# Graph network in float32: the preparation's transfers, buffers and table steps in another order

## The edit

The attributes `a_s` and the four small transfers into `w_node` are issued from ScalarE's queue in place of SyncE's, and SyncE issues its four loads of `xt` right behind the tiles' ends. `f0` has four buffers. On TensorE chunk 2 stands between the first two table steps, chunk 3 behind the second, and the rest follows the table steps: the turns of the source numbers behind chunk 8, those of `q` behind chunk 9, seven groups of `y` behind chunk 10, the other six and the turns of `rows` behind chunk 11, and chunks 12 and 13 last. VectorE copies the turned source numbers before it works out `q`; their store moves to SyncE's queue, as do constant stores ahead of the chunks' stores and the stores of `rows` ahead of the last chunk's.

```diff
@@ -127,7 +127,7 @@
         up1 = sb("up1", [P, P])
         wrap1 = sb("wrap1", [P, P])
         xt = sb("xt", [P, XT, CHF * P])
-        f0 = sb("f0", [P, 2, CHF, C])
+        f0 = sb("f0", [P, XT, CHF, C])
         a_s = sb("a_s", [P, NF])
         ps = pb("ps_prep", [P, 8, 512])
 
@@ -135,7 +135,7 @@
         weights = sem("p_weights")
         node_in = sem("p_node_in")
         xt_in = [sem(f"p_xt{i}") for i in range(XT)]
-        f0_out = [sem(f"p_f0{i}") for i in range(2)]
+        f0_out = [sem(f"p_f0{i}") for i in range(XT)]
         consts = sem("p_consts")
         dve = sem("p_dve")
         pool = sem("p_pool")
@@ -168,6 +168,7 @@
         by_tile = lambda t: t.rearrange("p (c e) -> p c e", e=P)
         dst_f, inside = work[:, 2, :], work[:, 3, :]
         step_of = q[0:NB, :]
+        SRC_AT, Q_AT, Y_AT, REST_AT = 8, 9, 10, 11
         FOUR = [(0, 4), (4, 8), (8, 12), (12, 13)]
         f0_v = g.f0.rearrange("(h p) w -> p h w", p=P)
         src, dst, prev = tl[:, :, 0:P], tl[:, :, P:2 * P], tl[:, :, 6 * P]
@@ -179,14 +180,9 @@
                 sp.dma_start(xt[:, c % XT, :], a["x_t"][:, c * CHF * P:(c + 1) * CHF * P]).then_inc(xt_in[c % XT], 16)
 
             sp.dma_start(ends, a["ends"].unsqueeze(0).broadcast_to([NB, 2, TILES])).then_inc(ends_in, 16)
-            load_xt(0)
-            sp.dma_start(a_s[:, :], a["a_in"]).then_inc(node_in, 16)
+            for c in range(XT):
+                load_xt(c)
             sp.wait_ge(w_ok, 1)
-            sp.dma_start(g.w_node[0:MUL, 0:MUL], a["w1_s"]).then_inc(node_in, 16)
-            for i in range(3):
-                sp.dma_start(g.w_node[MUL + i:P:3, MUL * (1 + i):MUL * (2 + i)], a["w1_v"]).then_inc(node_in, 16)
-            for c in range(1, XT):
-                load_xt(c)
             for q4 in range(4):
                 for h in range(2):
                     sp.dma_start(g.w_hidden[32 * q4 + 8 * h:32 * q4 + 8 * h + 8, HID * h:HID * h + HID],
@@ -202,22 +198,26 @@
             sp.dma_start(g.w_qvk[:, 2 * C:3 * C], a["wk"]).then_inc(weights, 16)
             sp.dma_start(g.b_scale[:, :], a["b_in"]).then_inc(weights, 16)
 
-            for c in range(NCHF):
-                sp.wait_ge(f0_ev, (c + 1) * CHF)
-                sp.dma_start(f0_v[:, CHF * c:CHF * c + CHF, :], f0[:, c % 2, :, :]).then_inc(f0_out[c % 2], 16)
-                if c + XT < NCHF:
-                    load_xt(c + XT)
             sp.wait_ge(fill_ok, 1)
             sp.dma_start(g.sums0[S * P:S * P + P, :], g.none0[:, :]).then_inc(stored, 16)
             sp.dma_start(g.sums1[S * P:S * P + P, :], g.none1[:, :]).then_inc(stored, 16)
             sp.dma_start(g.keep[0:1].unsqueeze(0), g.none0[0:1, 0:1]).then_inc(stored, 16)
-            sp.wait_ge(rows_kept, 1)
-            sp.dma_start(g.rows.rearrange("k (c p) -> c k p", p=P), rows_i[:, :, :]).then_inc(stored, 16)
-            sp.dma_start(g.chain_row.rearrange("(c p) -> c p", p=P), rows_f[:, 0, :]).then_inc(stored, 16)
-            sp.dma_start(g.keep[1:S + 1].rearrange("(c p) -> c p", p=P), rows_f[:, 1, :]).then_inc(stored, 16)
+            for c in range(NCHF):
+                if c == SRC_AT + 2:
+                    sp.wait_ge(src_kept, 1)
+                    sp.dma_start(g.src, src_i[:, :]).then_inc(stored, 16)
+                if c == NCHF - 1:
+                    sp.wait_ge(rows_kept, 1)
+                    sp.dma_start(g.rows.rearrange("k (c p) -> c k p", p=P), rows_i[:, :, :]).then_inc(stored, 16)
+                    sp.dma_start(g.chain_row.rearrange("(c p) -> c p", p=P), rows_f[:, 0, :]).then_inc(stored, 16)
+                    sp.dma_start(g.keep[1:S + 1].rearrange("(c p) -> c p", p=P), rows_f[:, 1, :]).then_inc(stored, 16)
+                sp.wait_ge(f0_ev, (c + 1) * CHF)
+                sp.dma_start(f0_v[:, CHF * c:CHF * c + CHF, :], f0[:, c % XT, :, :]).then_inc(f0_out[c % XT], 16)
+                if c + XT < NCHF:
+                    load_xt(c + XT)
             sp.wait_ge(stored, 16 * 7)
-            for i in range(2):
-                sp.wait_ge(f0_out[i], 16 * NCHF // 2)
+            for i in range(XT):
+                sp.wait_ge(f0_out[i], 16 * ((NCHF - 1 - i) // XT + 1))
 
         @block.gpsimd
         def _(gp):
@@ -322,18 +322,17 @@
             wide = lambda t: t.unsqueeze(2).broadcast_to([P, SC, P])
             v.tensor_copy(by_tile(src_f[:, :]), src).then_inc(src_ok, 1)
             link(v.tensor_copy(by_tile(dst_f), dst))
-            link(v.tensor_tensor(by_tile(q[:, :]), by_tile(dst_f), wide(base[:, :]), ALU.subtract))
-            link(v.tensor_scalar(inside, q[:, :], 0.0, None, ALU.is_ge))
-            link(v.scalar_tensor_tensor(inside, q[:, :], float(P - 1), inside, ALU.is_le, ALU.mult))
-            link(v.scalar_tensor_tensor(q[:, :], q[:, :], 1.0, inside, ALU.add, ALU.mult))
-            v.nop().then_inc(q_ok, 1)
             for lo, hi in FOUR:
                 v.wait_ge(dve_job, n + 1)
                 v.tensor_copy(src_i[:, lo * P:hi * P], ps[:, n % 2, 0:(hi - lo) * P]).then_inc(dve_took, 1)
                 n += 1
             v.wait_ge(dve_took, n)
             v.nop().then_inc(src_kept, 1)
-
+            link(v.tensor_tensor(by_tile(q[:, :]), by_tile(dst_f), wide(base[:, :]), ALU.subtract))
+            link(v.tensor_scalar(inside, q[:, :], 0.0, None, ALU.is_ge))
+            link(v.scalar_tensor_tensor(inside, q[:, :], float(P - 1), inside, ALU.is_le, ALU.mult))
+            link(v.scalar_tensor_tensor(q[:, :], q[:, :], 1.0, inside, ALU.add, ALU.mult))
+            v.nop().then_inc(q_ok, 1)
             first = by_tile(dst_f)[:, :, 0]
             link(v.tensor_copy(cont[:, 1, :], prev))
             link(v.tensor_tensor(cont[:, 0, :], cont[:, 1, :], first, ALU.is_equal))
@@ -379,22 +378,34 @@
 
         @block.scalar
         def _(act):
+            act.dma_start(a_s[:, :], a["a_in"]).then_inc(node_in, 16)
+            act.wait_ge(w_ok, 1)
+            act.dma_start(g.w_node[0:MUL, 0:MUL], a["w1_s"]).then_inc(node_in, 16)
+            for i in range(3):
+                act.dma_start(g.w_node[MUL + i:P:3, MUL * (1 + i):MUL * (2 + i)], a["w1_v"]).then_inc(node_in, 16)
             act.wait_ge(a_ok, 1)
-            for c in range(NCHF):
-                if c >= 2:
-                    act.wait_ge(f0_out[c % 2], 16 * (c // 2))
+
+            def f0_of(c):
+                if c >= XT:
+                    act.wait_ge(f0_out[c % XT], 16 * (c // XT))
                 for k in range(CHF):
                     b = CHF * c + k
                     act.wait_ge(f0_mm, b + 1)
-                    nc.scalar.activation(f0[:, c % 2, k, :], ps[:, 4 + b % 4, 0:C], ACT.Copy,
+                    nc.scalar.activation(f0[:, c % XT, k, :], ps[:, 4 + b % 4, 0:C], ACT.Copy,
                                          scale=a_s[:, b:b + 1]).then_inc(f0_ev, 1)
-            act.wait_ge(src_kept, 1)
-            act.dma_start(g.src, src_i[:, :]).then_inc(stored, 16)
-            for c in range(SC):
-                act.wait_ge(y_job, c + 1)
-                nc.scalar.activation(g.y[:, c * P:(c + 1) * P, :].rearrange("p s k -> p k s"),
-                                     ps[:, 2 + c % 2, :].rearrange("p (k s) -> p k s", k=4),
-                                     ACT.Copy).then_inc(y_took, 1)
+
+            def y_of(lo, hi):
+                for c in range(lo, hi):
+                    act.wait_ge(y_job, c + 1)
+                    nc.scalar.activation(g.y[:, c * P:(c + 1) * P, :].rearrange("p s k -> p k s"),
+                                         ps[:, 2 + c % 2, :].rearrange("p (k s) -> p k s", k=4),
+                                         ACT.Copy).then_inc(y_took, 1)
+            for c in range(NCHF):
+                f0_of(c)
+                if c == Y_AT:
+                    y_of(0, 7)
+                if c == REST_AT:
+                    y_of(7, SC)
 
         @block.tensor
         def _(pe):
@@ -412,6 +423,15 @@
                     nc.tensor.matmul(ps[:, 4 + b % 4, 0:C], xt[:, c % XT, k * P:(k + 1) * P], g.w_node[:, :],
                                      start=True, stop=True).then_inc(f0_mm, 1)
 
+            def y_of(lo, hi):
+                for c in range(lo, hi):
+                    if c >= 2:
+                        pe.wait_ge(y_took, c - 1)
+                    for k in range(4):
+                        last = nc.tensor.transpose(ps[:, 2 + c % 2, k * P:(k + 1) * P],
+                                                   y_rows[:, c, k * P:(k + 1) * P], g.ident[:, :])
+                    last.then_inc(y_job, 1)
+
             pe.wait_ge(node_in, 16 * 5)
             f0_of(0)
             f0_of(1)
@@ -419,11 +439,13 @@
             pe.wait_ge(many_ok, 1)
             nc.tensor.matmul(ps[0:NB, 0, 0:1], tri_s[0:NB, 0:NB], many[0:NB, 0:1], start=True,
                              stop=True).then_inc(dve_job, 1)
+            f0_of(2)
             pe.wait_ge(member_ok, 1)
             for c in range(SC):
```

(60 more changed lines are left out.)

## The computation

```python
def _L0_gnn_ref(...):                      # convolution, n = 12500 nodes, 200000 edges
    xs1 = jnp.einsum('nu,n,uw->nw', xs, a, w1_s) * inv1
    xv1 = jnp.einsum('nui,n,uw->nwi', xv, a, w1_v) * inv1
    h = jax.nn.silu(edge_scalar_attr @ Wfc1 * (1.0 / np.sqrt(NSC)))
    w = (h @ Wfc2 * (1.0 / np.sqrt(HID))).reshape(-1, 4, MUL)
    es = xs1[edge_src]
    ev = xv1[edge_src]
    ys = edge_attr[:, 0]
    yv = edge_attr[:, 1:4]
    ...
    edge_features = jnp.concatenate([m0, m3, m1.reshape(ne, 3 * MUL), m2.reshape(ne, 3 * MUL)], axis=1)
    mid = jax.ops.segment_sum(edge_features, edge_dst, num_segments=n)
    ...
def _L1_gnn_ref(...):                      # attention over the same edges, then a feed-forward part
    q, k, v = (x @ W).reshape(n, H, D) for Wq, Wk, Wv
    scores = jnp.einsum('ehd,ehd->eh', q[row], k[col]) / math.sqrt(D)
    ...
    out = jax.ops.segment_sum(v[row] * alpha[..., None], col, num_segments=n)
    ...
x = _layernorm(x + _L0_gnn_ref(x, node_vec1, node_vec1_n2, src, dst, ...), axis=-1)
x = _layernorm(x + _L1_gnn_ref(x, edge_index, ...), axis=-1)
```

## Baseline

| what | value |
|---|---|
| median of three runs | 5206.48 us (5200.94 to 5210.92) |
| the profiled execution's own time | 5206.9 us |
| its span in the trace | 5205.2 us |
| busy in the span: TensorE / VectorE / ScalarE / GpSimd | 3744.6 / 4103.2 / 1693.2 / 3654.5 us |
| first gather of the convolution starts | 109.76 us |

### Profiler output for the unedited kernel

How to read it: one execution, slowest core, us unless ns; L and a number is a source line. 1 busy time by engine, 2 the same in 40 slices (tenths; PEclk the granted TensorE clock), 3 DMA queues, 4 the chain that set the end, 5 groups by cost and what they waited for, 6 DMA issues and landing times. The chain is left out here.

```text
span 5205.2 us, 102058 instructions
## 1 busy us (share of the span) xinstructions
PE 3744.6 (72%) x17661; PEld 2928.2 (56%) x17661; DVE 4103.2 (79%) x10871; ACT 1693.2 (33%) x4033; POOL 3654.5 (70%) x3821
## 2 busy tenths in 40 slices
PE   5777777777777777767666766766667666673887
PEld 4555555555555555555465655656656565662665
DVE  3888888888888888876588888888788888873886
ACT  4444444444444444435211111111111111111776
POOL 2777777777777777741577777777777777772676
PEclk8899888888888888889888888888888888875999
DMA  5665444454554545456677777777777777772221
GB/s 169 203 195 176 150 154 151 155 155 152 154 155 153 156 150 158 152 160 194 179 219 216 218 219 219 216 219 219 221 215 219 220 220 216 222 212 73 67 71 50
DMA packets 1040004, 914.02 MB, mean 176 GB/s; under 512 B 147571, under 2 KB 956199, under 8 KB 1039951
## 3 DMA queue, kind: packets, MB, share of 16 engines
q0 software_dynamic: 134992, 334.41, 23.0%
q10 hardware_dynamic: 439440, 341.69, 20.0%
q1 hardware_dynamic: 465519, 237.35, 15.9%
HBM read 516.21 MB, written 396.77 MB: 175 GB/s over the span
## 5 line engine op out<-in xcount | busy, mean ns | idle before, releaser
L593 POOL DMA_INDIRECT c_x<-table_f,c_idx x1664 | 1664.6, 1000 | 568.9 <-issue 506.9
L1166 POOL DMA_INDIRECT e_qv<-table_qv,e_idx x1664 | 1656.4, 995 | 526.1 <-issue 492.1
L752 PE MATMUL c_ps_s<-c_msg,c_hot 128*128 128x256 f32 x3328 | 1007.6, 455 | 495.7 <-DVEq L702 471.6
L752 PEld LDWEIGHTS c_ps_s<-c_msg,c_hot 128*128 128x128 f32 x3328 | 701.9, 221 | 761.8 <-DVE c_out L712 610.2
L1355 PE MATMUL e_ps_o<-e_rhs,e_hot 128*128 128x144 f32 x3328 | 661.1, 338 | 515.2 <-DVE e_out L1239 341.5
L1355 PEld LDWEIGHTS e_ps_o<-e_rhs,e_hot 128*128 128x128 f32 x3328 | 520.6, 218 | 642.9 <-DVE e_out L1239 611.5
L712 DVE SCALAR_TENSOR_TENSOR c_out<-c_out,same_block,c_ps_s 128x256 f32<-128x256 f32 x1664 | 784.7, 472 | 15.1 <-DMA table_sums<-c_out 14.5
L1239 DVE SCALAR_TENSOR_TENSOR e_out<-e_out,same_block,e_ps_o 128x144 f32<-128x144 f32 x1664 | 600.3, 361 | 225.3 <-DMA table_sums<-e_out 81.1
L1178 ACT ACTIVATE e_hot_t<-e_ps_t 128x512 f32<-128x512 f32 x416 | 247.4, 595 | 1167.3 <-PE e_ps_t L1325 1114.4
L1336 PE MATMUL e_ps_k<-e_keys,e_hot_t 128*128 128x128 f32 x3328 | 566.4, 327 | 4.3 <-DMA e_keys<-table_k 3.3
L605 ACT ACTIVATE c_hid<-c_ps_h 128x256 f32<-128x256 f32 x416 | 159.4, 383 | 1193.9 <-PE c_ps_h L732 1165.1
(11 more groups left out here) (237 smaller groups left out, 4596.5 us busy)
## 6 DMA issues: line engine op xcount, KB each, us to landing
table_sums<-c_out ACTq DMA_DIRECT2D x416, 512.0 KB
table_sums<-e_out ACTq DMA_DIRECT2D x416, 288.0 KB
e_keys<-table_k SPq DMA_DIRECT2D x1664, 64.0 KB
c_attr<-in_attr SPq DMA_DIRECT2D x1664, 4.0 KB
c_x<-table_f,c_idx POOLq DMA_INDIRECT x1664
e_qv<-table_qv,e_idx POOLq DMA_INDIRECT x1664
table_resets<-reset SPq DMA_DIRECT2D x8, 1664.0 KB, 7.1
e_reset<-table_resets SPq DMA_DIRECT2D x104, 128.0 KB
```

The source lines that it names most:

```text
L593: gp.indirect_dma_start(x_src[:, u % 4, k, :], None, g.f0, bass.IndirectOffsetOnAxis(ap=idx[:, h, c:c + 1], axis=0)).then_inc(gathered[u % ...
L752: last = nc.tensor.matmul(ps_s[u % 2][k // 2][:, W0 * (k % 2):W0 * (k % 2) + W0], hot[:, u % 2, k, :], msg[:, u % 2, k, :], start=True, st ...
L1166: gp.indirect_dma_start(qv[:, h, c, :], None, g.qv, bass.IndirectOffsetOnAxis(ap=idx[:, h, c:c + 1], axis=0)).then_inc(gathered[h][q], 16)
```

## Forecast, written ahead of the run

Small weights and table bound the preparation until the tiles, then TensorE's fixed order: q 64, turns to 67, four chunks 9.5, attributes 12.2, end near 89, last store near 93; about 12 us saved, so 5194 us, range 5186 to 5203.

## Measured

The edit hardly moved the run time (-0.27%).

| what | before | after |
|---|---|---|
| median of eight runs each | 5202.82 us (5200.51 to 5210.92) | 5190.15 us (5178.81 to 5199.85) |
| ratio, with its 95% interval | | 0.9973 [0.9961, 0.9985] |
| the profiled execution's own time, its span | 5206.9, 5205.2 us | 5199.85, 5198.1 us |
| first gather of the convolution starts | 109.76 us | 96.75 us |

The change saves 12.7 us by the medians (8 to 20 us by the interval of the ratio). In the two traces the first gather starts 13.0 us earlier. The profiled execution of the changed kernel was the longest of its eight, so its span alone (7.1 us shorter) understates the saving.

What follows compares the result with a forecast made beforehand.

Steps and rivals of the forecast that it cites:

- That only the preparation counts, and its end passes through to the time: Preparation, about 106 of 5206 us: only it changes, so the saving is how much earlier the convolution's first gather starts.
- The start, estimated 3 us earlier on a queue of its own: Start of TensorE and table steps: small weights no longer queue behind tiles' ends and an input chunk; near 10, not 13.09 us.
- Tiles in near 51 us: Arrival of the tiles' gathers, released by the table: near 51 us instead of 54.05, after a start 3 us earlier.
- Chunks 0 to 8 done by then: TensorE's row chunks: four buffers and chunks 2 and 3 among table steps finish chunks 0 to 8 by the tiles' arrival.
- q at 64, its turns to 67, four chunks 9.5, attributes 12.2, all done at 89, last store landed at 93: Series behind the tiles: q some 2.5 us later after them than before, turns 3 us, chunks 2.1 us each plus handover.
- Part of the gain is lost while TensorE waits for q: TensorE behind the tiles: chunk 9 alone doesn't fill its wait for q; no size given for the loss.
- The other side: twice the row traffic delays the tiles by 15 us: During the gathers: doubled row traffic delays tiles some 15 us, end moves past 109.76, about 5212 us; chance of slower 0.03.

## Looking back

### Why the prediction was right, and where it was right by luck

The forecast was 5194 us, some 12 us or 0.24% less, from a preparation that ends earlier; measured were 5190.15 us, ratio 0.9973 [0.9961, 0.9985], and a first gather of the convolution at 96.75 us instead of 109.76.

**The main cause of the outcome.** Row chunks of 2 us each moved out of the stretch behind the gathered tiles into time in which TensorE and ScalarE had been idle ahead of them. In the kernel before, TensorE waited for the table steps with two chunks done, and seven chunks stood between `q` (ready at 64.6 us) and its turns at 86.3 us. With the change `q` is ready at 64.3 us and the turns follow at 64.45, with four chunks left. Two parts of that were measured: chunks 2 and 3 among the table steps (taken out of the change, the first gather fell back from 96.75 to 103.27 us; put alone into the kernel before, it gained 3.2 us) and four row buffers (taken out: 99.77 us; alone: 4.3 us earlier, and no time that could be measured). They make up 7.5 us alone and 9.5 us by what their removal cost, out of 13.0. The rest must lie in the other parts, or in how all of them work together, and no run separates that: the small transfers on ScalarE's queue, and VectorE's copies of the source numbers ahead of `q`. The traces point to the copies: with four buffers alone TensorE stood 7.5 us for them with seven chunks behind it. What remains of the new order behind the tiles, turns and attributes between chunks 9 to 13, is no cause of the gain: with `q`, attributes and chain rows put back behind the last chunk, their stores too, the first gather started at 88.29 us, and the kernel took 0.9964 [0.9951, 0.9978] of its time before.

**That only the preparation counts, and its end passes through to the time.** Right: 13.0 us in the trace, 12.7 us in the medians. The sameness of both is partly luck, since the medians' difference is known to 8 to 20 us only and the unchanged rest varied by 15 us between the profiled executions.

**The start, estimated 3 us earlier on a queue of its own.** Mis-sized. The weights' last transfer was in at 11.48 us instead of 13.09, 1.6 us (in the five kernels that issue them so, between 11.46 and 12.23); the first product started at 12.28 instead of 13.09, because then the first chunk's input was last. The Trainium skill, "DMA: Bandwidth & Descriptors", section "Issuing engines are not separate DMA queues", says that transfers from several engines run on the same 16 DMA engines and interleave. The trace agrees: issued by 3.9 us on an empty queue, the small transfers still took 7.6 us beside the tiles' ends and the four inputs on the other queue.

**Tiles in near 51 us.** They came at 49.37, 4.7 us earlier than before: 1.7 from the weights' earlier arrival, 2.2 from shorter products, and 0.8 from issue to arrival of the gathers. So luck helped: the start gave about half of the 3 us that the estimate of 51 rested on, and the clock, which the prediction didn't have, gave the rest and more. The 13 small products of the second table step took 3.48 us instead of 5.71, since chunk 2 in front of them kept TensorE at work: the granted clock was 0.86 of full in that stretch, and 0.50, all of it at 1.2 GHz, in the kernel before, where the engine had stood idle for 3.7 us. The kernel before with the two chunks put there had 1.00 and 3.06 us, and the change with the two chunks taken out had 0.50 and 5.71 again. The Trainium skill, "TensorE: Matmul & The Clock Gate", section "What's actually happening", says that the throttled state is the default one and that activity releases it. These runs agree as far as the products go, at the upper level with work ahead and at the lower one without; but one chunk of work didn't hold it for long: in the change chunk 3, right behind the products, ran at 0.50.

**Chunks 0 to 8 done by then.** Missed by one: chunk 8's input, asked for at 36.92 us while the gathers ran, came only at 50.43 us, after TensorE had waited 8.9 us, and the turns of the source numbers stood behind it. Put behind chunk 7, they made `q` ready 1.5 us earlier; the first gather came 0.6 us earlier, too little to tell from the spread of one program.

**q at 64, its turns to 67, four chunks 9.5, attributes 12.2, all done at 89, last store landed at 93.** Measured: 64.3; 67.7 to the last turn; the last row of `f0` at 88.7; the barrier behind the last store at 93.75. The sizes behind `q` stood. `q` came right by two errors that cancelled: tiles 1.6 us earlier than forecast, and 15.0 us from there to `q` instead of 13.

**Part of the gain is lost while TensorE waits for q.** Right, and it is the larger finding: 6.3 us of idle time just ahead of the turns, and with `q`, attributes and chain rows behind the last chunk the first gather came 8.5 us earlier still.

**The other side: twice the row traffic delays the tiles by 15 us.** Neither came about. From the first gather's issue to the tiles' arrival took 21.75 us (27.62 to 49.37) with 2.11 MB of rows beside the gathers, and 22.5 us before (31.52 to 54.05) with 1.73 MB; the DMA engines' share was 0.93 and 0.89. So the traffic grew by 22%, not to twice, and what twice would cost isn't shown.

### What to carry to other kernels

In engines that take their work in a fixed order, independent work belongs ahead of a wait that is known to come, not behind it: here four more chunks of 1.9 to 2.8 us, done while VectorE made `q` instead of behind it, brought the first gather 8.5 us forward, 1.7 of them because a small store and not a chunk's was then the last. Interleaving two streams was no gain by itself; ask for each wait what is ready to fill it, and look at what is left when the last input has come. Buffers and order are to be tried together, since here four buffers alone changed no time that could be measured, and filler work alone ran into the two buffers' stores (one wait of 11.1 us).

### What the runs showed of the hardware

A short idle time ahead of small products cost more than the idle time alone: after 3.7 us without work the 26 recorded matmuls behind it ran all at 1.2 GHz, 5.71 us instead of the 3.06 us that they took at a granted clock of 1.00. The fall can also come late: in the change, after 1.9 us of idle time, the products began at 1.00 and the chunk behind them, without a pause, ran all at 0.50.

Gathers of 5.13 MB that ran beside row loads and stores, with the DMA engines' busy share at 0.88 to 0.93, arrived no later with more row traffic, as far as it was varied: in the eight kernels they took 21.5 to 22.7 us from first issue to arrival, with 1.73 to 2.34 MB of rows beside them; 22.0 us with the most. What waited was the row input queued beside them: in the change chunk 8's was asked for at 36.92 us and came at 50.43.
